# Transposes three slots behind the scores, and projections and FFN tiles on other slots, in a fused attention and FFN layer

**Profiler page.** The page is one execution under the profiler, slowest core; times in us unless marked ns, Lnnn a source line. Parts: engine busy times, 40 slices in busy tenths (PEclk is TensorE's granted clock), DMA queues, the critical chain, the costliest instruction groups (busy, mean ns, idle before and its releaser), DMA issues.

```text
span 3783.7 us, 76003 instructions
## 1 busy us (share of the span) xinstructions
PE 3193.0 (84%) x21879; PEld 2598.9 (69%) x21879; DVE 2579.9 (68%) x5148; ACT 1931.0 (51%) x4758; POOL 1755.5 (46%) x1952
## 2 busy tenths in 40 slices
PE   4888888888888888988898888898888888888865
PEld 3666677776777677776677767777677776777654
DVE  4556666776666767677666776767676776666767
ACT  3555555554555455555455555555555555555431
POOL 4444444454445444445444445444444444444531
PEclk8999899999999999999999999999999999999987
DMA  7333332233332333233332333233333233333320
GB/s 238 91 94 105 104 99 76 79 104 95 81 92 78 94 107 79 79 86 92 103 95 78 83 92 101 74 93 91 93 94 82 75 109 91 84 81 87 89 71 17
DMA packets 226651, 345.74 MB, mean 91 GB/s; under 512 B 56720, under 2 KB 101776, under 8 KB 226320
## 3 DMA queue, kind: packets, MB, share of 16 engines
q1 hardware_dynamic: 226320, 342.07, 33.0%
HBM read 112.21 MB, written 25.17 MB: 36 GB/s over the span
## 4 chain that ended last, share of the span: by engine, by line
PE 47%; DVE 27%; issue 12%; POOL 4%; ACT 4%; SPq 3%; DMA 1%; DVEq 1%; ACTq 1%; POOLq 0%
PE ps L756 9%; PE ps L773 8%; PE ps L651 7%; PE ps L653 7%; PE ps L652 7%; DVE nmax L1083 7%; DVE rot L1049 4%; PE ps L740 4%; PE ps L741 4%; POOL arena L1265 2%; DVE fstats L1004 2%; ACT arena L925 2%; DVE h L1014 2%; DVE qtmp L1120 1%; DVE qtmp L1012 1%
## 5 line engine op out<-in xcount | busy, mean ns | idle before, releaser
L1265 POOL TENSOR_SCALAR arena<-arena,rinv 128x128 f32<-128x128 f32 (+7 forms) x1029 | 782.9, 761 | 1759.2 <-DVE rinv L1091 1757.9
L902 ACT ACTIVATE arena<-ps,nmax 128x128 f32<-128x128 f32 (+7 forms) x1029 | 764.6, 743 | 1402.1 <-DVE nmax L1083 1396.7
L1083 DVE TENSOR_REDUCE nmax<-ps 128x1 f32<-128x128 f32 (+7 forms) x1029 | 770.0, 748 | 480.8 <-PE ps L743 473.7
L756 PE MATMUL ps<-identf,arena 128*128 128x128 f32 x4612 | 747.1, 288 | 251.8 <-POOL arena L1265 140.2
L925 ACT COPY arena<-ps 128x512 f32<-128x512 f32 (+3 forms) x1539 | 693.0, 485 | 123.4 <-PE ps L773 92.4
L756 PEld LDWEIGHTS ps<-identf,arena 128*128 128x128 f32 x4612 | 508.7, 144 | 355.0 <-issue 165.7
L740 PE MATMUL ps<-kh,qs 128*128 128x384 f32 (+5 forms) x1541 | 569.6, 371 | 105.5 <-ACT v L878 70.1
L773 PE MATMUL ps<-arena,v 128*64 128x256 f32 (+1 forms) x5120 | 559.1, 365 | 0.0
L741 PE MATMUL ps<-kl,qs 128*128 128x384 f32 (+5 forms) x1541 | 540.5, 352 | 0.0
L773 PEld LDWEIGHTS ps<-arena,v 128*64 128x64 f32 x5120 | 346.8, 137 | 167.4 <-issue 3.0
L1251 POOL TENSOR_TENSOR rot<-rot 128x512 f32<-128x512 f32 x263 | 358.1, 1362 | 91.3 <-DVE rot L1049 91.3
(11 more groups left out here) (222 smaller groups left out, 6225.1 us busy)
## 6 DMA issues: line engine op xcount, KB each, us to landing
qs<-rot SPq DMA_DIRECT2D x1040, 64.0 KB, 2.0
kh<-rot SPq DMA_DIRECT2D x1040, 64.0 KB, 2.0
kl<-rot SPq DMA_DIRECT2D x1040, 64.0 KB, 2.0
w_in<-win_split SPq DMA_DIRECT2D x65, 512.0 KB, 3.7
w_v<-wv_split SPq DMA_DIRECT2D x33, 512.0 KB, 3.3
w_out<-wout_split SPq DMA_DIRECT2D x33, 512.0 KB, 3.8
resid<-in_x SPq DMA_DIRECT2D x9, 1024.0 KB, 5.4
mid<-resid SPq DMA_DIRECT2D x32, 256.0 KB, 2.3
```

The costliest lines, as they stand in the source:

```text
L756: mm = pe.transpose(ps[:, 4 + tg % 2, j * P:(j + 1) * P], prob(u, (j0 + j) * P, P), identf[:, :])
L902: act.activation(prob(u, 0, w).rearrange("p (c k) -> p c k", k=chunk), src, ACT.Exp, bias=nmax[:, u % STATS:u % STATS + 1], scale=1.0, acc ...
L1083: dve.tensor_reduce(nmax[:, u % STATS:u % STATS + 1], ps[:, b0:b0 + w // chunk, 0:chunk], axis=AX.XY, op=ALU.max, negate=True).then_inc(ma ...
L1265: pool.tensor_scalar(pr, pr, rinv[:, u % STATS:u % STATS + 1], 1.0, ALU.mult, ALU.mult).then_inc(prob_ok, 1)
```

**Timings so far.**

| | us |
|---|---|
| median of three runs | 3791.27 (3786.3 to 3795.46) |
| the profiled execution | 3785.51 |
| its span in the profile | 3783.7 |
| TensorE matmuls (PE), busy | 3193.0 (84%) |
| VectorE (DVE), busy | 2579.9 (68%) |
| ScalarE (ACT), busy | 1931.0 (51%) |
| GpSimd (POOL), busy | 1755.5 (46%) |

**Computes.**

```python
def attn(x, W_in, b_in, W_out, b_out):       # x (8, 1024, 256), 16 heads of 64
    q, k, v = split_heads(x @ W_in.T + b_in)
    q, k = rope(q, sin, cos), rope(k, sin, cos)
    att = softmax(causal(q @ k.T / sqrt(64)))
    return merge_heads(att @ v) @ W_out.T + b_out

def ffn(x):                                  # 704 hidden units
    # fp4_linear quantises x and w to FP4 in blocks of 16, then multiplies
    h = silu(fp4_linear(x, w_gate)) * fp4_linear(x, w_up)
    return fp4_linear(h, w_down)

x = x + attn(layernorm(x), W_in, b_in, W_out, b_out)
x = x + ffn(layernorm(x))
```

**Modification.** Transposes and their copies stand three slots behind the scores, and in TensorE's list they come before the product with v. The q and k pieces stand in every second slot, not in four in a row; the v pieces are spread from slots 5 to 8 over slots 5, 9, 13 and 17, and go through PSUM bank 6, which they share with the products with v, the layernorm and the output projection; a table gives each user of the bank the one before it to wait for. The FFN tiles begin at slots 3 and 19 in place of 6 and 20, with other distances within a tile. The slots of rope and layernorm are moved to fit, and some loads and stores change places. The tail is written out twice in place of a loop, and leaves out what the first tile has then done already.

```diff
-LAG = 2
+LAG = 3
-XT_SLOT, GU_SLOT, HT_SLOT, DN_SLOT = 3, (4, 6, 7, 9), (14, 15), 16
-FFN0 = (6, 20)
+XT_SLOT, GU_SLOT, HT_SLOT, DN_SLOT = 3, (4, 6, 8, 10), (15, 16), 17
+FFN0 = (3, 19)
-... ("qh", (10, 10, 10, 10, 11, 11, 12, 12, 13))
+... ("qh", (11, 11, 11, 12, 12, 12, 13, 13, 13))
-V_SLOT = (5, 6, 7, 8)
-ROPE_ADD, ROPE_LO = ((2, 3), (4, 5)), ((5, 6), (7, 8))
-ROPE_HI = ((3, 4), (5, 6))
+QK_AT = (0, 2, 4, 6)
+V_SLOT = (5, 9, 13, 17)
+ROPE_ADD, ROPE_LO = ((3, 4), (7, 8)), ((5, 6), (9, 10))
+ROPE_HI = ((4, 5), (8, 9))
-def v_bank(k):
-    return (1, 3, 1, 7)[k]
-LN_STAT, LN_NORM = (7, 9, 11, 13), (8, 10, 12, 14)
-LN_SLOT = (8, 12, 13, 16)
+LN_STAT, LN_NORM = (7, 9, 13, 15), (8, 10, 14, 16)
+LN_SLOT = (10, 12, 17, 18)
+BANK6 = {}
+for _last in (False, True):
+    _users = [(PV_SLOT + 4 * k, 0, "pv", k) for k in range(NBLOCK)]
+    _users += [(at, 1, "v", k) for k, at in enumerate(V_SLOT)]
+    _users += [(at, 2, "ln", k) for k, at in enumerate(LN_SLOT) if _last]
+    _users += [(at, 3, "proj", k) for k, at in enumerate(PROJ_SLOT)]
+    _users.sort()
+    for _before, _user in zip([(0, 0, None, 0)] + _users, _users):
+        BANK6[(_last, *_user[2:])] = _before[2:]
...
+        def begun(k, j, at):
+            return (k, j) == (0, 0) and at + FFN0[0] <= SLOTS - UNITS
...
@@ loads and stores
                 if s.last:
+                    sp.wait_ge(rope_mul, 4 * s.qkv(1) + 2)
+                    settle(sp)
+                    for k in range(2):
+                        ln_load((s.b + 1) % B, k)
+                place(s.qkv(1), 1, 0)
+                if s.last:
                     sp.wait_ge(rope_mul, 4 * s.qkv(1) + 4)
                     settle(sp)
-                    for k in range(LN_CHUNKS):
+                    for k in range(2, LN_CHUNKS):
                         ln_load((s.b + 1) % B, k)
-                place(s.qkv(1), 1, 0)
...
+                if s.last:
+                    mid_store(s, 0)
                 place(s.qkv(0), 0, 1)
                 if s.last:
-                    for c in range(3):
+                    for c in (1, 2):
                         mid_store(s, c)
-                if s.last:
                     sp.wait_ge(mid_out[0], 16 * (s.b + 1))
                     settle(sp)
                     ffn_load(s.b, 0, 0)
@@ TensorE
-                bank = ps[:, v_bank(k), :]
+                bank = filler
-                if k < 2:
-                    pe.wait_ge(rope_mul, 4 * s.qkv(1) + k + 3)
-                elif k == 2:
-                    pe.wait_ge(v_ok, 4 * s.n + 1)
+                bank6_free(pe, s, "v", k)
...
-                if u == 8:
-                    pe.wait_ge(v_ok, 4 * s.n + 3)
+                if u in (8, 9):
+                    pe.wait_ge(rope_mul, 4 * s.qkv(1) + u - 5)
...
-            steps(pe, (scores, pv, transposes, ffn, fill, proj))
-            with pe.Fori(0, 2) as j:
+            steps(pe, (scores, transposes, pv, ffn, fill, proj))
+            for j in range(2):
                 for slot in range(-1, TAIL_SLOTS):
                     for k, stream in enumerate(tail):
-                        ffn_piece(stream, tail_count(k, j), slot - FFN0_TAIL[k])
+                        if not begun(k, j, slot - FFN0_TAIL[k]):
+                            ffn_piece(stream, tail_count(k, j), slot - FFN0_TAIL[k])
```

More of the change, by code:

```diff
@@ L117 @@
 CHAIN = {}
-for _kind, _at in (("ln", (-1, -1, -1, 0)), ("qx", (0, 0, 0, 1, 1, 1, 2, 2, 2)), ("qh", (10, 10, 10, 10, 11, 11, 12, 12, 13))):
+for _kind, _at in (("ln", (-1, -1, -1, 0)), ("qx", (0, 0, 0, 1, 1, 1, 2, 2, 2)), ("qh", (11, 11, 11, 12, 12, 12, 13, 13, 13))):
     for _k, _slot in enumerate(_at):
@@ L451, in pt_free, with bank6_free @@
                 eng.wait_ge(pv_mm, NBLOCK * s.n + last)
[L453 to L462, removed]
+        def bank6_free(eng, s, kind, k):
+            before, at = BANK6[(s.last, kind, k)]
+            if before == "pv":
+                eng.wait_ge(y_lo, NBLOCK * s.n + at + 1)
+            elif before == "v":
+                eng.wait_ge(v_ok, 4 * s.n + at + 1)
+            elif before == "ln":
+                eng.wait_ge(ln_lo, LN_CHUNKS * (s.b + 1) + at + 1)
+            elif before == "proj":
+                eng.wait_ge(proj_add, 4 * (s.n + 1) + at + 1)
             else:
-                eng.wait_ge(proj_add, 4 * (s.n + 1) + projected)
+                eng.wait_ge(proj_add, 4 * (s.n + 1))
         block = ctx.enter_context(nc.Block())
@@ L702, in fill @@
                 for p in range(2):
-                    if 0 <= slot - QKV0[p] < 4:
-                        qk_piece(s.qkv(p), slot - QKV0[p], s.row(p))
+                    if slot - QKV0[p] in QK_AT:
+                        qk_piece(s.qkv(p), QK_AT.index(slot - QKV0[p]), s.row(p))
                 if slot in V_SLOT:
@@ L707, in fill @@
                 if s.last and slot in LN_SLOT:
-                    bank6_free(pe, s, slot)
+                    bank6_free(pe, s, "ln", LN_SLOT.index(slot))
                     ln_piece(s.b + 1, LN_SLOT.index(slot), filler)
@@ L713, in proj @@
                     c = PROJ_SLOT.index(slot)
-                    bank6_free(pe, s, slot)
+                    bank6_free(pe, s, "proj", c)
                     if c == 0:
@@ L767, in pv @@
                     pe.wait_ge(v_ok, 4 * s.n + c + 1)
-                bank6_free(pe, s, slot)
+                bank6_free(pe, s, "pv", k)
                 nj = 2 * (c + 1)
@@ L830, in fw @@
                             pe.wait_ge(fw_q, u + 1)
-                            pe.wait_ge(v_ok, 4 * s.n + 4)
                         if r > 0:
@@ L841, in ffn @@
                 if s.ffn:
-                    if slot == FFN0[0] + XT_SLOT:
-                        pe.wait_ge(v_ok, 4 * s.n + 4)
                     for m in range(2):
                         ffn_piece(streams[m], s.nf, slot - FFN0[m])
-            steps(pe, (scores, pv, transposes, ffn, fill, proj))
-            with pe.Fori(0, 2) as j:
+            steps(pe, (scores, transposes, pv, ffn, fill, proj))
+            for j in range(2):
                 for slot in range(-1, TAIL_SLOTS):
                     for k, stream in enumerate(tail):
-                        ffn_piece(stream, tail_count(k, j), slot - FFN0_TAIL[k])
+                        if not begun(k, j, slot - FFN0_TAIL[k]):
+                            ffn_piece(stream, tail_count(k, j), slot - FFN0_TAIL[k])
         @block.scalar
@@ L877, in v_part @@
                 act.wait_ge(v_mm, 4 * s.n + k + 1)
-                act.copy(v[:, 2 * k:2 * k + 2, :], ps[:, v_bank(k), :].rearrange("p (t c) -> p t c", c=VW)).then_inc(v_ok, 1)
+                act.copy(v[:, 2 * k:2 * k + 2, :], filler.rearrange("p (t c) -> p t c", c=VW)).then_inc(v_ok, 1)
             def fill(s, slot):
@@ L990, in _ @@
             steps(act, (y_part, exp, ffn, pt_copies, fill))
-            with act.Fori(0, 2) as j:
+            for j in range(2):
                 for slot in range(-1, TAIL_SLOTS):
                     for k, stream in enumerate(tail):
-                        ffn_piece(stream, tail_count(k, j), slot - FFN0_TAIL[k])
+                        if not begun(k, j, slot - FFN0_TAIL[k]):
+                            ffn_piece(stream, tail_count(k, j), slot - FFN0_TAIL[k])
         @block.vector
@@ L1066, in qkv @@
                 for p in range(2):
-                    k = slot - 1 - QKV0[p]
-                    if 0 <= k < 4:
+                    if slot - 1 - QKV0[p] in QK_AT:
+                        k = QK_AT.index(slot - 1 - QKV0[p])
                         if k % 2 == 0:
@@ L1231, in _ @@
                 dve.memset(stream.h[:, FF:FFP], 0.0)
-            with dve.Fori(0, 2) as j:
+            for j in range(2):
                 for slot in range(-1, TAIL_SLOTS):
                     for k, stream in enumerate(tail):
+                        if begun(k, j, slot - FFN0_TAIL[k]):
+                            continue
                         ffn_chain(stream, tail_count(k, j), slot - FFN0_TAIL[k])
@@ L1326, in _ @@
             steps(pool, (bias, ln, rope, normalise, ffn))
-            with pool.Fori(0, 2) as j:
+            for j in range(2):
                 for slot in range(-1, TAIL_SLOTS):
                     for k, stream in enumerate(tail):
-                        ffn_piece(stream, tail_count(k, j), slot - FFN0_TAIL[k])
+                        if not begun(k, j, slot - FFN0_TAIL[k]):
+                            ffn_piece(stream, tail_count(k, j), slot - FFN0_TAIL[k])
 def kernel(L0_attn_x, L0_attn_W_in, L0_attn_b_in, L0_attn_W_out, L0_attn_b_out, L0_ffn_w_gate, L0_ffn_w_up, L0_ffn_w_down):
```

**Effect.** Slower: a run takes 2.2% more time than it did.

The changed kernel took 3872.52 us (3864.05 to 3875.83) against 3788.78 us of the kernel before, each the median of four runs: a ratio of 1.0215, with a 95% interval of 1.0192 to 1.0239. It is 83.7 us slower.

The account below looks back on a forecast made before the run. TensorE was taken to bound the steady part, busy 3193.0 of 3783.7 us; 180 us of its waits saved less 90 us of costs gave 3791 - 90, about 3700 us, range 3580 to 3800 us.

Parts of the forecast that it names:

- the third slot of lag: Transposes and copies three slots behind the scores: 90 us of TensorE's waits saved, about 40 us lost on ScalarE.
- hidden GpSimd delays: Transposes' 140.2 us wait behind GpSimd's normalisation, delayed by rope operations: one slot more of lag saves 90 us.
- the ring of three buffers: Exponential waits for its slot's transposes, they for ScalarE's copies: about 40 us; at worst 154 us (any slowdown over 0.2%: 0.17).
- the sum: The forecast's total of TensorE waits saved, 180 us, less costs of 90 us: net 90 us.
- the wait for v: Scores on TensorE wait 70.1 us for copies of v; pieces leave the score banks, so 60 us is saved.
- the FFN chain: FFN transposes wait 113.1 us for VectorE; a slot more ahead of them saves 30 us.
- a load: First FFN tile read three slots sooner, its load behind a late store: some 3 us in seven batches, 20 us cost.
- waits that move elsewhere: Other waits that move to another instruction were counted as a cost of 30 us.

**Why the prediction was wrong.**

It forecast 3700 us and a gain of 2.3%; the kernel became 2.2% slower. The main cause: the transposes and copies were moved one slot further behind the scores, and the product with v, which needs the copies of four units, stayed in its slot. That left one slot in place of two between the last copy and the product. With the new places, a lag of two and the old order the kernel took 3761.69 us, with a lag of three and the transposes ahead of the product 3872.52 us: the lag costs 110.8 us, and the places give 27.1 us (3788.78 to 3761.69). The order by itself is not the cost: in a kernel with a lag of three and four probability buffers, putting the product back ahead of the transposes made it 58 us slower (3841.36 to 3899.26 us).

**That the third slot of lag is a gain of 50 us, 90 for hidden GpSimd delays less 40 for the ring of three buffers.** This step failed. The delays were hidden, and more than forecast: the transposes' wait for GpSimd went from 140.2 us to nothing. But hidden idle time is not saved time. The lag and the order, put into the kernel before with nothing else, cut that wait to 3.5 us and made the kernel 120 us slower. The step never asked what else reads the copies. The slots show where it went. In the fourteen middle steps of batches 2 to 8 (a batch has four steps of 32 slots), the slots 11, 15, 27 and 31, all with a product and with as many transposes at either lag, last (from the last matmul of a slot's scores to that of the next slot's) 16.2 us together with the new places and a lag of two, and 22.0 us in the changed kernel. The 5.8 us of those four are as much as the whole step is longer (106.05 to 111.84 us); what the other slots gain and lose cancels. Slot 11 shows how. PE in the kernel with the new places and a lag of two (start, duration, line, idle before in brackets):

```profile
1940.94 0.23 PE L758 MATMUL ps<-mask_t,identb 128*128 128x128 bf16 x1
1941.10 1.73 PE L788 MATMUL ps<-arena,v 128*64 128x256 f32 x16
1942.77 0.76 PE L771 MATMUL ps<-identf,arena 128*128 128x128 f32 x5
1943.29 0.41 PE L669 MATMUL ps<-wgT,hqT 128*128 128x352 f32 x1
```

The same slot in the changed kernel:

```profile
2003.40 0.23 PE L758 MATMUL ps<-mask_t,identb 128*128 128x128 bf16 x1
2003.46 0.60 PE L771 MATMUL ps<-identf,arena 128*128 128x128 f32 x4
2005.32 0.33 PE L771 MATMUL ps<-identf,arena 128*128 128x128 f32 x1 [1.25 <-ACT arena L938]
2005.58 1.74 PE L788 MATMUL ps<-arena,v 128*64 128x256 f32 x16
2007.24 0.43 PE L669 MATMUL ps<-wgT,hqT 128*128 128x352 f32 x1
```

And ScalarE in it:

```profile
2003.80 0.90 ACT L915 ACTIVATE arena<-ps,nmax 128x768 f32<-128x768 f32 x1 [0.30 <-issue]
2004.69 0.58 ACT L938 COPY arena<-ps 128x512 f32<-128x512 f32 x1
```

With a lag of two the product (L788) starts as soon as the scores are done, runs for 1.73 us, and ScalarE catches up under it; the five transposes behind it wait for nothing. With a lag of three four transposes take 0.60 us and the fifth waits 1.25 us for a copy of the unit before, the very copy that the product needs too; ScalarE has it in its list behind the exponential that began at 2003.80 us, and so begins it only at 2004.69 us. From the mask matmul to the first gate product it is 2.35 us in one and 3.84 us in the other. The wait is booked on the transposes, so that the list of waits did not point at the product; it did once the product was put ahead of them, in the kernel with four buffers, where it waited 227.2 us. Nor is all of the loss idle time: of the 5.8 us of a middle step 2.3 are matmuls that ran longer (busy 93.8 to 96.1 us for the same work), at a granted clock of 0.97 to 0.98 where it had been 0.97 to 1.00.

**That the ring of three buffers is the strongest way to a slower kernel, for 154 us.** The side was right and the mechanism small. ScalarE did wait 180.7 us for the transposes in its own slot; with a fourth buffer that wait was gone and the kernel took 3841.36 us, 31 us less. The 40 us that the sum itself held for it were near.

**That a product left in its place is no term.** It was not in the sum at all, and it is the term that decided. With four buffers and the product first, moving the product and the users of its bank one slot later took the kernel from 3899.26 to 3810.71 us, 88.5 us. In the changed kernel itself the same move brought a middle step from 111.84 to 107.69 us on average (106.05 us with a lag of two), and the whole only from 3872.52 to 3841.5 us, because it lengthened the last step of each batch from 122.8 to 128.9 us. With a lag of two, moving the product and the users of its bank one slot earlier took the kernel from 3761.69 to 4125.36 us, and the product waited 324.0 us for the copies; other shifts are in these 364 us. In every run the users of the bank moved with the product, so how much of the 110.8 us the distance makes by itself is not measured; in the middle steps the move gave back 4.15 of 5.79 us.

**That the places give 90 us less 50.** The sum had 60 us for the wait for v and 30 us for the FFN chain, less 20 us for a load and 30 us for waits that move elsewhere. The forecast of 40 us was of the right size, for 27.1 us were measured, but that is luck: the sum counted only idle time, and with the places alone TensorE's idle time did not fall, it rose from 590.7 to 626.3 us in the profiled runs. What fell is the time in which its matmuls ran, from 3193.0 to 3134.7 us, a term that the sum put at nothing ("Nothing in the diff takes work from TensorE"). The mean granted clock rose from 0.94 to 0.96, and in the middle steps from 0.95 to 0.97 before to 0.97 to 1.00, where the same matmuls took 93.8 us in place of 97.3 us.

The waits were not those of the sum either. In the changed kernel the scores' wait of 70.1 us for v is gone, but the layernorm's transposes wait 44.5 us for it; the FFN's second transposes gained 85 us instead of 30. The FFN tile now begins in slots that also hold rope, and its first transposes wait for VectorE's quantisation: 45.5 us before, 123.6 us with the places alone, 177.8 us with the lag as well. With these transposes one slot later they waited 22.1 us, the product with v waited 156.6 us for ScalarE's copies, and the kernel took 3890.36 us. Middle steps became shorter with the places alone (110.36 to 106.05 us on average), the last steps of a batch longer (118.0 to 123.1 us).

**That an earlier FFN tile waits some 20 us for its load.** VectorE waited 22.9 us for it in the changed kernel and not at all before, so the size was right. What this wait of VectorE cost the kernel, no run shows.

**What to carry to other kernels.**

When a stage of a software pipeline is moved back by a slot, everything that reads its result has lost a slot of slack: move the readers too, or look at what stands between. A wait that goes away in the list need not be time won; ask what in-order work ran meanwhile and what becomes the next to wait. Compare TensorE's busy time too, and not only its waits: here the places won by shorter matmuls while the waits grew. And a change of two parts is tried in halves first: here one half was a gain of 27 us, hidden under a loss of 111 us. Read the lengths of many steps and not of one: a single step with the product moved (105.5 us) looked like a full recovery, and the mean (107.69 us) was not.

**What the runs showed of the hardware that was not expected.**

A wait of a few microseconds can cost TensorE more than its length. In one place of the changed kernel it was idle for 3.06 us ahead of the FFN's first transposes at 2157.86 us; the granted clock was 1.00 (the level of 2.4 GHz) in a stretch before it and 0.67 in the one after, a mixture of both levels:

```profile
2150.00:2154.50 4.50, 4.50 (x32) 3.81 (x32) 3.92 (x12) 1.35 (x4) 1.75 (x2) 1.00 0.00 0
2157.80:2163.00 5.20, 5.14 (x23) 3.56 (x24) 2.29 (x7) 1.70 (x5) 2.09 (x3) 0.67 0.11 27
```

```profile
2152.08 0.40 PE L670 MATMUL ps<-xT,w_in 128*128 128x512 f32 x1
2157.86 0.44 PE L800 MATMUL ps<-identf,qtmp 128*128 128x128 f32 x2 [3.06 <-DVE qtmp L1028]
2158.45 0.63 PE L670 MATMUL ps<-xT,w_in 128*128 128x512 f32 x1
```

The 512-wide matmuls took 0.63 us there and 0.40 us before. The Trainium skill ("TensorE: Matmul & The Clock Gate", What's actually happening) states that the clock is halved after idleness and released by activity; the trace agrees. In the middle steps of 105.5 to 105.9 us, with the places alone or with the product moved in the change, the granted clock was 1.00, and in those of 112.2 us of the change 0.97.

VectorE slows beside GpSimd. A 128x256 multiply of the quantisation (L1021) started at 2152.39 us while a rope operation of GpSimd (2151.83 us, 1.31 us long) ran, and took 1.03 us, against a median of 418 ns:

```profile
L1021 DVE TENSOR_TENSOR qtmp<-qtmp,fstats x58: 414/418/1039, 488.5 to 3794.3; 128x256 f32<-128x256 f32 x58
```

(durations in ns: least, median, largest). Nothing lies between: the 28 of these 58 multiplies that overlap a rope operation of GpSimd took 1.01 to 1.04 us each, and the other 30 took 0.41 to 0.42 us. Of another operation of the same chain (L1026) 56 overlap one and took 1.04 to 1.18 us, and 2 do not and took 0.41 to 0.42 us. The Trainium skill ("GPSIMD Engine Reference", Specifications) says that GpSimd shares its SBUF interface with VectorE, and contends with instructions that have two SBUF inputs; these have two, and the trace agrees. The chain as a whole did not slow down by the change, though: the means of its six 128x256 operations that took more than 0.5 us each before add up to 4.5 us a tile before and 3.2 us after.
